# Graph attention on one core: VectorE's step begins with the weighting and makes its additions late; one-hot products in halves

## What was changed

VectorE's step now begins with `weigh` and makes `add_windows` behind the logits and three softmax pieces. TensorE's products into psA move to the head of its step, in two halves with their own waits; `msg` gets a second buffer. The softmax's last result is written into `total` in place of `alpha`, and `g.lr` is kept in BF16.

```diff
-        msg, hot, lr = sb("msg", [P, GE]), two("hot", [P, GE]), two("lr", [P, GT])
+        msg, hot, lr = two("msg", [P, GE]), two("hot", [P, GE]), two("lr", [P, GT])
...
-        both, w, total, alpha = sb("both", [SR, 2, ROW]), sb("w", [SR, ROW]), sb("total", [SR, ROW]), sb("alpha", [SR, ROW])
+        both, w, total = sb("both", [SR, 2, ROW]), sb("w", [SR, ROW]), sb("total", [SR, ROW])
... ScalarE
-                        wait_pos(eng, win_ok, t.n - 1)
+                        wait_pos(eng, win_ok, 2 * (t.n - 1))
... TensorE, step
+                    if (t := p.group(mix)) is not None:
+                        before = p.group(mix + 1)
+                        eng.wait_ge(msg_ok, t.n + 1)
+                        eng.wait_ge(hot_ok, t.n + 1)
+                        for half in range(2):
+                            if before is not None:
+                                eng.wait_ge(added, adds_through(before) - GT // 2 * (1 - half))
+                            for k in range(GT // 2 * half, GT // 2 * (half + 1)):
+                                ins = eng.matmul(win[:, P * k:P * k + P], msg[t.pair][:, P * k:P * k + P], hot[t.pair][:, P * k:P * k + P],
+                                                 start=True, stop=True)
+                            ins.then_inc(win_ok, 1)
                     if layer == 2 and (t := p.group(1)) is not None:
...
-                    if (t := p.group(mix)) is not None:
-                        eng.wait_ge(msg_ok, t.n + 1)
-                        eng.wait_ge(hot_ok, t.n + 1)
-                        if (before := p.group(mix + 1)) is not None:
-                            eng.wait_ge(added, adds_through(before))
-                        for k in range(GT):
-                            ins = eng.matmul(win[:, P * k:P * k + P], msg[:, P * k:P * k + P], hot[t.pair][:, P * k:P * k + P],
-                                             start=True, stop=True)
-                        ins.then_inc(win_ok, 1)
... VectorE, add_windows
-                        eng.wait_ge(win_ok, t.n + 1)
                         for k in range(GT):
+                            if k % (GT // 2) == 0:
+                                eng.wait_ge(win_ok, 2 * t.n + 1 + k // (GT // 2))
... weigh
-                        wait_pos(eng, win_ok, t.n)
+                        wait_pos(eng, win_ok, 2 * (t.n - 1))
... VectorE, step
                 def step(p):
-                    add_windows(p)
+                    weigh(p)
                     if layer == 2:
                         edge_scores(p)
                     else:
                         edge_sums(p)
+                    if layer == 3:
                         edge_logits(p)
                     if (k := p.chunk(soft + 1)) is not None:
                         chain_max(k)
...
                     if (k := p.chunk(soft + 3)) is not None:
                         share(k)
-                    weigh(p)
+                    add_windows(p)
                     places(p)
...
-        g.lr, g.rank0, g.block0 = sb("lr", [P, NT]), sb("rank0", [1, NT], I32), sb("block0", [1, NT], I32)
+        g.lr, g.rank0, g.block0 = sb("lr", [P, NT], BF16), sb("rank0", [1, NT], I32), sb("block0", [1, NT], I32)
```

More of the change, by code:

```diff
@@ L1492, in step @@
                         for j in range(2):
-                            ins = eng.transpose(pairs[:, j], alpha[:, P * j:P * j + P], g.ident[0:SR, 0:SR])
+                            ins = eng.transpose(pairs[:, j], total[:, P * j:P * j + P], g.ident[0:SR, 0:SR])
                         ins.then_inc(alpha_ps, 1)
@@ L1580, in weigh @@
                         eng.wait_ge(alpha_ps, t.chunk + 1)
-                        wait_pos(eng, win_ok, t.n)
+                        wait_pos(eng, win_ok, 2 * (t.n - 1))
                         values = V[t.slot][:, :].rearrange("p (k w) -> p k w", w=W)[:, :, 0:F].rearrange("p k (h f) -> p k h f", h=HEADS)
-                        eng.tensor_tensor(msg[:, :].rearrange("p (k h f) -> p k h f", k=GT, h=HEADS), values,
+                        eng.tensor_tensor(msg[t.pair][:, :].rearrange("p (k h f) -> p k h f", k=GT, h=HEADS), values,
                                           bcast(weights_ps[:, t.side, GT * t.j:GT * t.j + GT, :], 3, HD), ALU.mult).then_inc(msg_ok, 1)
@@ L1639, in shift @@
                     done(k, 12)
+                    wait_pos(eng, alpha_ps, k.c)
                     soft_op(k, 13, eng.scalar_tensor_tensor(total[:, :], both[:, 0, :], floor, both[:, 1, :], ALU.max, ALU.max))
@@ L1678, in share @@
                     done(k, 31)
-                    wait_pos(eng, alpha_ps, k.c)
-                    soft_op(k, 32, eng.tensor_tensor(alpha[:, :], w[:, :], total[:, :], ALU.mult))
+                    soft_op(k, 32, eng.tensor_tensor(total[:, :], w[:, :], total[:, :], ALU.mult))
                 def step(p):
-                    add_windows(p)
+                    weigh(p)
                     if layer == 2:
```

## The program it belongs to

```python
# layer 2
e = leaky(e_src[src] + e_dst[dst]);  seg_max = segment_max(e, dst)
exp_e = exp(e - max(seg_max, 0)[dst])
alpha = exp_e / (segment_sum(exp_e, dst)[dst] + EPS)
out = segment_sum(alpha[..., None] * h[src], dst)
# layer 3
e_att = (nodes[senders] @ Ws + bs) + edges @ We + be
recv = nodes[receivers] @ Wr + br
logits = mish(e_att + recv) @ attn_w + attn_b
w = exp(logits - segment_max(logits, receivers)[receivers])
w = w / segment_sum(w, receivers)[receivers]
out = segment_sum(w * e_att, receivers)
```

## Where the time went without the edit

| | before |
|---|---|
| time, median of 3 runs | 6147.08 us |
| profiled execution | 6151.53 us, span 6149.7 us |
| TensorE matmul busy | 4215.2 us (69%) |
| VectorE busy | 4103.9 us (67%) |
| ScalarE busy | 2916.0 us (47%) |
| GpSimd busy | 3942.3 us (64%) |
| 5200 to 5400 us (layer 3): TensorE, VectorE, ScalarE, GpSimd busy | 148.02, 166.61, 140.63, 132.78 us |
| 4100 to 4300 us (layer 2): the same | 177.44, 120.95, 75.52, 152.46 us |

### One profiled run, no edit

How to read it: one execution, slowest core, us unless ns; L and a number is a source line. 1 busy time by engine, 2 the same in 40 slices (tenths; PEclk the granted TensorE clock), 3 DMA queues, 4 the chain that set the end, 5 groups by cost and what they waited for, 6 DMA issues and landing times. The chain is left out here.

```text
span 6149.7 us, 89108 instructions
## 1 busy us (share of the span) xinstructions
PE 4215.2 (69%) x22663; PEld 3451.4 (56%) x22664; DVE 4103.9 (67%) x7351; ACT 2916.0 (47%) x4702; POOL 3942.3 (64%) x3442
## 2 busy tenths in 40 slices
PE   5146666665688888888837489988844777777762
PEld 4123333334566666666625489988834676776651
DVE  9369999995455555555534156555555788888875
ACT  0068888882244444444411033333321676777761
POOL 0367777774388888888840777777704766666633
PEclk5578999896688888888855555556566888888875
DMA  0186666763255555555533233333302433333321
GB/s 10 23 247 216 215 215 215 219 215 97 78 92 92 92 93 96 92 92 95 92 68 84 74 85 85 86 90 86 76 15 77 130 112 108 110 109 109 110 57 42
DMA packets 562705, 660.62 MB, mean 107 GB/s; under 512 B 132735, under 2 KB 411296, under 8 KB 562336
## 3 DMA queue, kind: packets, MB, share of 16 engines
q1 hardware_dynamic: 325090, 394.91, 20.9%
q0 software_dynamic: 197568, 223.52, 19.9%
q10 hardware_dynamic: 39776, 38.80, 2.1%
HBM read 519.55 MB, written 137.37 MB: 107 GB/s over the span
## 5 line engine op out<-in xcount | busy, mean ns | idle before, releaser
L1195 POOL DMA_INDIRECT sums<-fs_total_b,fs_to_b x392 | 617.7, 1576 | 119.9 <-issue 97.6
L1195 POOL DMA_INDIRECT sums<-fs_total_a,fs_to_a x392 | 612.2, 1562 | 119.6 <-issue 92.7
L1377 POOL DMA_INDIRECT at_V<-table,at_idx_a x392 | 411.8, 1051 | 200.6 <-issue 109.1
L1538 DVE TENSOR_TENSOR acc<-acc,psA 128x128 f32 x784 | 226.3, 289 | 467.9 <-PE psA L1476 448.5
L467 POOL DMA_INDIRECT G_a<-in_x,idx_a x392 | 406.4, 1037 | 203.9 <-issue 129.4
L1377 POOL DMA_INDIRECT at_V<-table,at_idx_b x392 | 407.3, 1039 | 200.2 <-issue 141.9
L467 POOL DMA_INDIRECT G_b<-in_x,idx_b x392 | 414.5, 1057 | 123.7 <-issue 123.7
L1377 POOL DMA_INDIRECT at_V<-table_heads,at_idx_a x392 | 386.3, 986 | 119.4 <-issue 118.8
L1377 POOL DMA_INDIRECT at_V<-table_heads,at_idx_b x392 | 384.6, 981 | 119.4 <-issue 117.3
L1476 PE MATMUL psA<-at_hot_a,at_msg 128*128 128x128 f32 x1568 | 335.6, 401 | 164.0 <-DVE at_msg L1583 163.6
L1155 DVE TENSOR_TENSOR fs_away<-fs_away,fs_first 128x8 f32<-128x8 f32 x98 | 16.4, 167 | 604.4 <-DMA sums<-fs_total_a,fs_to_a 302.6
(11 more groups left out here) (436 smaller groups left out, 12406.1 us busy)
## 6 DMA issues: line engine op xcount, KB each, us to landing
dist_a<-in_ew SPq DMA_DIRECT2D x49, 512.0 KB
dist_b<-in_ew SPq DMA_DIRECT2D x49, 512.0 KB
ef_a<-in_ef SPq DMA_DIRECT2D x49, 512.0 KB
ef_b<-in_ef SPq DMA_DIRECT2D x49, 512.0 KB
rows<-rows_sb_a SPq DMA_DIRECT2D x49, 512.0 KB
rows<-rows_sb_b SPq DMA_DIRECT2D x49, 512.0 KB
fs_row_a<-in_src SPq DMA_DIRECT2D x49, 512.0 KB
fs_row_b<-in_src SPq DMA_DIRECT2D x49, 512.0 KB
```

The costliest lines, as they stand in the source:

```text
L1195: pool.indirect_dma_start(d["sums"][k % NA], bass.IndirectOffsetOnAxis(ap=to[t.slot][:, k:k + 1], axis=0), total[t.slot][:, P * k:P * k + ...
L1377: pool.indirect_dma_start(V[t.slot][:, k * W:(k + 1) * W], None, table, bass.IndirectOffsetOnAxis(ap=idx[t.pair][:, k:k + 1], axis=0)).the ...
L1538: eng.tensor_tensor(sums[:, cols], sums[:, cols], win[:, P * k:P * k + P], ALU.add).then_inc(added, 1)
```

## Measured

Slower: a run takes 12.1% more time than it did.

The changed kernel takes 6887.4 us (median of 4 runs, 6883.29 to 6903.52) against 6148.4 us of the kernel before (4 runs): a ratio of 1.1207, 95% interval 1.1187 to 1.1226. The profiled execution has a span of 6901.7 us for 6149.7.

What follows compares the result with a forecast made beforehand. It took layer 3 as bound by a VectorE-TensorE cycle and layer 2 by GpSimd's gathers, both becoming one ring after the change: +510 us and +150 us, forecast 6790 us, 8 times in 10 between 6600 and 6950.

Steps and rivals of the forecast that it cites:

- a ring with VectorE: Layers 3 and 2: products at TensorE's head await VectorE's late additions; the edge product behind them holds VectorE's next step.
- The ring of a normal step in layer 3: Layer 3 attention: additions, products, edge product, edge sum, logits and hand-overs in series, 15.3 us before softmax pieces.
- The softmax terms: Layer 3: softmax pieces on top of the ring, 18 us per seven groups, 2.6 each, giving about 17.9 us.
- the number of steps: Layer 3 and layer 2 loops: the added time per group was counted on 98 groups.
- +510 us: Layer 3 attention: about 17.9 us per group for 12.7, over 98 groups.
- Layer 2 was the term that was too small: Layer 2: the ring exceeds the gathers' 10.2 us per group by 1.5 us on 98 groups, +150 us.
- The switch from GpSimd's gathers to the ring as the limit: Layer 2: gathers set the pace before at 10.2 us per group; afterwards the slower ring does.
- the ring's size: Layer 2: 0.85 + 3.4 + 3.85 + 0.45 + 0.5 = 9.1 us, with softmax pieces 11.7 us.
- The strongest way to the other side: Layer 3: edge product out before late additions are needed saves 99 us per 800, about 6030 us; faster 4%.

## Afterwards

### Why the prediction was right, and where its steps missed

**The main cause: moving TensorE's one-hot products ahead of its edge product closes a ring with VectorE.** The one-hot products of a group (weighted rows times one-hot rows) need the buffer psA emptied by VectorE's additions into the accumulators, which VectorE makes late in its step; the edge product stands behind them in TensorE's list, and VectorE's next step can do little before its edge sum, which takes that edge product over. The prediction said this, and it holds: in the loop of layer 3 VectorE's idle time ahead of the edge sum went from 0.0 us in a stretch of 800 to 211 us in one of 1600. With the products alone put back behind the edge product, and VectorE's new order kept, the kernel took 6065.7 us instead of 6887.4: 822 us hang on the place of this block. With VectorE's order alone put back it took 6948.0 us. There the ring closes through the weighting instead of the additions: TensorE stood idle for 271 us in 600 ahead of the products until the weighting was done. So the late additions are not the cause by themselves: with the products at the head, each order of VectorE makes something that they need late in its step. With both put back it took 6077.9 us.

**The ring of a normal step in layer 3 (one without softmax pieces).** The prediction summed half the additions, products, edge product, edge sum, logits and 0.5 us of hand-overs to 15.3 us. The trace has 16.3 to 16.8. The terms missed were 0.85 us of VectorE issuing with nothing to wait for ahead of its additions, which had been hidden by the wait; 0.97 instead of 0.85 us until the products start; and 9.5 to 9.9 us from their start to the edge sum, for which the sum had 9.3 with its hand-overs. The additions' place on the ring was tested by size: with all eight of them awaited instead of four, the kernel took 7074.4 us, 187 more, and in the two profiled executions 163 more in the attention loops, 0.93 us for each of some 175 steps where the products started 0.92 us later.

**The softmax terms and the number of steps.** The softmax pieces were put at 2.6 us a group. Seven consecutive steps of layer 3 take 19.74, 22.38, 16.28, 16.80, 16.84, 19.70 and 21.67 us from edge sum to edge sum, 19.1 in the mean for 17.9 predicted: steps with a softmax piece cost up to 6 us more than a normal one. Over the whole loop, from the first weighting to the last edge sum, it is 18.7 us a step for 12.7 before. On the other side the sum counted 98 such steps, though the ring exists only from the first weighting to the last edge product, 87 steps, and the steps behind it became 19 us shorter in all. Errors of opposite sign made +510 us out of what measured +514; this match is partly luck. The terms 6147, 510 and 150 add up to 6807 us; the prediction gave 6790, so 17 us of what it fell short of the measured time are this difference.

**Layer 2 was the term that was too small: +150 us predicted, +247 measured.** The switch from GpSimd's gathers to the ring as the limit was right (120 gathers in 200 us for 157). The step that failed is the ring's size: 13.2 us a step where the prediction had 11.7, over 88 steps. It took the edge product of layer 2 (16 narrow products, 32 matmuls in the trace) at 3.85 us throughout, from a single row of the trace before. In the kernel after it also takes 6.83, in 18 of 60 cases, 4.7 us in the mean: 0.9 us more. The bare time ahead of the additions is as much again (57.8 us for 67 groups), and the 3.6 us from the start of the one-hot products to the edge product add 0.2. Together that is more than the 1.5 us missing, so the softmax pieces took less than their 2.6 us here. Two edge products of this kernel:

```profile
4101.18 6.83 PE L1451 MATMUL psC<-xe,at_hotT_b 128*128 x32
...
4116.90 3.78 PE L1441 MATMUL psA<-at_hot_b,at_msg_b 128*128 128x128 f32 x16 [6.48 <-DVE recv L1541]
4120.47 3.73 PE L1451 MATMUL psC<-xe,at_hotT_a 128*128 x32
```

and the granted clock of these two stretches (the seventh number):

```profile
4101.20:4107.90 6.70, 6.70 (x33) 6.70 (x32) 0.00 (x0) 3.50 (x9) 2.84 (x3) 0.50 0.30 82
4120.50:4124.10 3.60, 3.60 (x34) 3.60 (x34) 0.00 (x0) 3.35 (x9) 0.67 (x1) 0.97 0.42 109
```

At 0.50 of full speed (1.2 GHz) the same work takes 6.83 us, near full speed (2.4 GHz) 3.73. The kernel before has both kinds too, 35 of 71 long from 3700 to 4500 us, but its layer 2 was bound by gathers, which hid the long kind; on a ring each of them counts. The Trainium skill, TensorE: Matmul & The Clock Gate, Part 1, says that 1.2 GHz is the clock's default and that activity of the array releases it to 2.4. By that rule a wait can leave the engine at the lower level, and in this kernel the trace agrees: the products into psA take 3.78 us behind idle times of 2.6 as well as 7.5 us, and the clock in them is 0.50 (4151.1 to 4154.5 us, behind 2.56 us of idle time and an edge product at 0.94). Not every wait does it: with the products alone put back behind the edge product, one batch of them took 2.05 us behind 2.38 us of idle time.

**The strongest way to the other side** was a TensorE that gets its edge product out before the late additions, put at about 6030 us. The 99 us of idle time for 63 groups that it would save are 154 us over 98 groups, so its own rows give 5993. In this kernel the lists are carried out in order, so it could not happen. With the products put back it does, and measured 6065.7 us, 82 us below the kernel before.

**What the halves bring.** The prediction gave the two halves no credit, and while the ring is open they bring 70 us: with both orders back but halves kept the kernel took 6077.9 us, and with the additions waiting for both halves 6152.7. VectorE's new order on top of the halves is worth only 12 us more, the difference of 6077.9 and 6065.7. In the profiled executions it made layer 3 longer, 1124 us for 1115 from first to last weighting, and layer 2 shorter, 949 for 967; its gain lies in the last steps of each loop, when no edge product is left (49 and 62 us for 65 and 79). What it would bring without the halves was not measured; with it the additions hardly wait for the products any more (34.9 of the 37.3 us idle ahead of them for 48 groups are "issue"). The Trainium skill, Perfetto Trace Analysis, section Optimizing Scalar/DVE Operations, advises breaking up instructions of a Scalar or Vector engine that is not saturated but causes bubbles on others, so that work may be completed sooner. Here it is a wait that was split, on TensorE's products, and the effect is of that kind: the idle time ahead of the additions fell from 1.57 to 0.95 us a group.

### What to carry to other kernels

When a block is moved to the head of an in-order engine's list, ask what stands behind it and who needs that first. A block that waits for something late in the partner's step drags all later blocks of its own list onto the ring, however ready they are. Write down the cycle (who waits for whom across one step) before moving work in both lists; here the move of TensorE's block cost 822 us, and VectorE's new order brought 12 where that block stayed behind. If the gain sought is an earlier start, a semaphore increment for each half of the output gave 70 us with no reordering, 67 of them in layer 3, where VectorE had waited for the products, and next to none in layer 2, where the gathers set the pace.

### What the hardware did that I had not expected

The same 32 narrow matmuls take about 3.7 or 6.8 us by the granted clock, and a tighter step does not always get the higher one. With the register loads of the additions moved to the head of VectorE's step, TensorE's idle time ahead of the products in layer 2 fell (2.82 us for 3.54 in one pair of like steps), yet the granted clock from 3700 to 4500 us was 0.55 for 0.59, and the median matmul of the edge products went from 253 to 354 ns. Layer 3 won 39 us and layer 2 lost 26, and the kernel took 6890.6 us for 6887.4. Register loads on VectorE were free before, under a wait, and showed as 0.85 us of "issue" per step as soon as that wait was gone; with the loads moved, 0.2 us of it was left in front of the additions.
